# Second LayerNorm applied and de-quantised by ScalarE, rounded by a conversion to int8, with its steps for batches 2 and 3 ahead of the convolution

**Trace summary.** One profiled execution on the slowest core, in us unless ns is written; L12 is line 12 of the kernel. 1 busy time (PEld: TensorE's weight loads), 2 busy tenths in 40 slices (PEclk: granted clock), 3 DMA queues, 4 the chain that ended last, 5 costly groups with the idle time before them and its releaser, 6 DMA issues.

```text
span 74.3 us, 1492 instructions; the slowest of 8 cores (72.2 to 74.3 us)
## 1 busy us (share of the span) xinstructions
PE 64.6 (87%) x542; PEld 48.7 (66%) x542; DVE 52.0 (70%) x150; ACT 36.9 (50%) x83; POOL 25.2 (34%) x40
## 2 busy tenths in 40 slices
PE   4999999899999999999999999959889989278620
PEld 2375564999978889889678667827677663165500
DVE  1040367699900557889997599999997999999740
ACT  3401007950629972553099637987869873204000
POOL 7800046294597000302032035143222225902500
PEclk9999999999999999999999999999999999999999
DMA  1799999994000000000000000000000000000033
GB/s 11 228 190 206 275 310 344 349 304 135 10 0 0 0 0 9 0 0 4 0 0 9 0 0 4 0 0 0 0 9 0 0 0 0 0 0 0 1 75 76
DMA packets 3137, 4.74 MB, mean 64 GB/s; under 512 B 229, under 2 KB 2041, under 8 KB 3131
## 3 DMA queue, kind: packets, MB, share of 16 engines
q1 hardware_dynamic: 2892, 4.49, 21.6%
q10 hardware_dynamic: 239, 0.16, 0.9%
HBM read 4.37 MB, written 0.28 MB: 63 GB/s over the span
## 4 chain that ended last, share of the span: by engine, by line
PE 58%; DVE 29%; issue 4%; ACT 3%; POOL 1%; DVEq 1%
PE pair L275 14%; PE pair L223 7%; PE pair L229 7%; PE pair L247 5%; PE pair L290 5%; PE pair L255 5%; DVE sl L773 4%; PE pair L345 3%; DVE hq L816 3%; PE pair L303 3%; PE pair L273 3%; DVE sl L777 2%; PE pair L390 2%; DVE sl L787 2%; DVE u L809 2%
## 5 line engine op out<-in xcount | busy, mean ns | idle before, releaser
L223 PE MATMUL pair<-idle 128*128 128x512 bf16 x44 | 15.7, 432 | 0.9 <-DVE idle L824 0.9
L275 PE MATMUL pair<-k,qblk 128*128 128x69 f32 x80 | 12.3, 288 | 0.0
L345 PE MATMUL pair<-xdT,w 128*128 128x138 f32 x64 | 10.8, 291 | 1.8 <-DVE sl L777 0.9
L345 PEld LDWEIGHTS pair<-xdT,w 128*128 128x128 f32 x64 | 9.3, 190 | 4.0 <-DVE sl L777 2.3
L275 PEld LDWEIGHTS pair<-k,qblk 128*128 128x128 f32 x80 | 11.6, 192 | 0.0
L949 POOL TENSOR_TENSOR qblk<-q,small 128x552 f32<-128x552 f32 x6 | 7.5, 1274 | 3.2 <-ACT q L489 3.2
L696 DVE TENSOR_REDUCE mx<-pair 128x5 f32<-128x345 f32 x8 | 4.1, 510 | 5.8 <-PE pair L275 5.8
L528 ACT ACTIVATE sl<-pair,small,taps_w 128x138 f32<-128x138 f32 x16 | 7.1, 461 | 1.6 <-PE pair L345 1.6
L273 PE MATMUL pair<-causal,rows 69*128 69x69 bf16 x40 | 7.9, 198 | 0.0
L957 POOL TENSOR_TENSOR h<-att,yb 69x256 f32<-69x256 f32 x4 | 2.9, 723 | 13.3 <-DVE att L713 13.2
L223 PEld LDWEIGHTS pair<-idle 128*128 128x128 bf16 x44 | 4.6, 109 | 3.9 <-issue 1.7
(11 more groups left out here) (92 smaller groups left out, 123.3 us busy)
## 6 DMA issues: line engine op xcount, KB each, us to landing
xin<-in_x SPq DMA_DIRECT2D x4, 256.0 KB, 5.3
w<-in_w1T SPq DMA_DIRECT2D x1, 1024.0 KB, 11.3
w<-in_w2T SPq DMA_DIRECT2D x1, 1024.0 KB, 14.1
wqk<-in_wqkT SPq DMA_DIRECT2D x1, 512.0 KB, 7.9
wv<-in_wvT SPq DMA_DIRECT2D x1, 256.0 KB, 9.2
fb<-in_bands SPq DMA_DIRECT2D x1, 181.5 KB
big<-in_late SPq DMA_DIRECT2D x1, 162.5 KB, 8.0
out<-res SPq DMA_DIRECT2D x1, 128.0 KB
```

Source lines behind the costliest of these rows:

```text
L223: pe.matmul(bank[at], idle[:].broadcast_to((P, P)), idle[:].broadcast_to((P, 512)), start=True, stop=True, skip_group_check=True)
L275: mm = pe.matmul(bk[:, c * T:(c + 1) * T], qblk[:, m, j, c * P:(c + 1) * P], k[:, m, tok(j)], start=False, stop=c == QC - 1, skip_group_ch ...
L345: mm = pe.matmul(bank[FFN_BANKS[n % len(FFN_BANKS)]][:, 0:width(g)], w1[:, c, m * P:(m + 1) * P], xdT[:, c, toks(g)], start=c == 0, stop=c ...
```

**Timings so far.**

| what | value |
| --- | --- |
| time, median of 3 runs | 76.59 us (76.43 to 76.66) |
| time of the profiled execution | 76.21 us |
| its span on the slowest core | 74.3 us |
| TensorE busy (matmul) | 64.6 us, 87% |
| VectorE busy | 52.0 us, 70% |
| ScalarE busy | 36.9 us, 50% |
| GpSimd busy | 25.2 us, 34% |

**Computes.**

```python
h = _L0_tok_ref(x, L0_tok_h0)                    # two wavelet low-pass levels: 256 -> 131 -> 69 tokens
h = h + _L0_attn_ref(_layernorm(h), W, b)        # 16 heads, causal
h = h + _L0_ffn_ref(_layernorm(h), w1, conv_w, conv_b, w2)

def act_quant(x):                                # per token
    scale = 127.0 / jnp.clip(jnp.max(jnp.abs(x), axis=-1, keepdims=True), 1e-05)
    return jnp.clip(jnp.round(x * scale), -128, 127) / scale
# ffn: h = act_quant(x) @ ternary(w1).T; depthwise conv of 3 taps over tokens; silu; act_quant(h) @ ternary(w2).T
```

**Change tried.** The subtraction and scaling of the second LayerNorm move from VectorE to ScalarE, with a new small VectorE instruction that makes the shift (minus mean over deviation). VectorE multiplies by the quantisation scale and writes int8, in place of adding a large constant; ScalarE multiplies the integers by the step. The entries are placed anew in the lists of VectorE, ScalarE and TensorE.

```diff
@@ -119,7 +119,8 @@
         am = sb("am", [T, B])
         amc = sb("amc", [T, B])
         asc = sb("asc", [T, B])
-        xs = sb("xs", [T, B, C])
+        h_sh = sb("h_sh", [T, B])
+        xs = sb("xs", [T, B, C], mybir.dt.int8)
         xd = sb("xd", [T, B, C])
         xdT = sb("xdT", [P, CK, W])
@@ -446,10 +447,13 @@
                 keep_clock(1, 0)
             keep_clock(3, 0)
             turn_xd(2)
-            for m in range(4, FK):
+            for m in range(4, 6):
                 hidden(0, m)
                 keep_clock(1, 0)
             turn_xd(3)
+            for m in range(6, FK):
+                hidden(0, m)
+                keep_clock(1, 0)
             for m in range(6):
                 hidden(1, m)
                 keep_clock(1, 0)
@@ -508,6 +512,16 @@
                 if j >= 2:
                     act.wait_ge(o_pe, j - 1)
                 act.copy(oT[:, j % 2].rearrange("p a t -> p (a t)"), bank[0][:, 0:W]).then_inc(oT_kept, 1)
+
+            def second_norm(j):
+
+                act.wait_ge(h_shift, j + 1)
+                act.activation(x2[:, j], h1[:, j], ACT.Identity, bias=h_sh[:, j:j + 1], scale=h_rs[:, j:j + 1]).then_inc(x2_done, 1)
+
+            def unquantise(j):
+
+                act.wait_ge(xs_done, j + 1)
+                act.activation(xd[:, j], xs[:, j], ACT.Copy, scale=amc[:, j:j + 1]).then_inc(xd_done, 1)
 
             def keep_xd(j):
@@ -596,6 +610,8 @@
                 exponentials(n)
                 if n == UNITS - 2:
                     keep_o(n // NT - 1)
+                    unquantise(0)
+                    second_norm(1)
                     continue
                 if n == UNITS - 1:
                     keep_xd(0)
@@ -604,6 +620,7 @@
                     keep_o(n // NT - 1)
                 if n == UNITS // 2:
                     keep_v(1)
+                    second_norm(0)
                 if n == 3:
                     sign_weights(0, 0)
                 if n == 4:
@@ -611,23 +628,30 @@
                 if n == 5:
                     sign_weights(1, 0)
             keep_o(B - 1)
+            unquantise(1)
             keep_xd(1)
             sign_weights(1, 1)
+            second_norm(2)
             act.activation(unused[:], ones[0:1, 0:1], ACT.Silu)
-            for m in range(4):
-                middle_tap(0, m)
-                if m % 2:
-                    right_tap(0, m // 2)
+            middle_tap(0, 0)
+            middle_tap(0, 1)
+            right_tap(0, 0)
+            second_norm(3)
+            unquantise(2)
+            middle_tap(0, 2)
+            middle_tap(0, 3)
+            right_tap(0, 1)
             keep_xd(2)
             silu(0, 0)
+            unquantise(3)
             middle_tap(0, 4)
             middle_tap(0, 5)
             right_tap(0, 2)
+            keep_xd(3)
             silu(0, 1)
             middle_tap(0, 6)
             middle_tap(0, 7)
             right_tap(0, 3)
-            keep_xd(3)
             silu(0, 2)
             middle_tap(1, 0)
             middle_tap(1, 1)
@@ -664,11 +688,6 @@
                 dve.wait_ge(counted, j + 1)
                 dve.tensor_scalar(ve[:, j:j + 1], mv[:, j, 1:2], EPS, None, ALU.add).then_inc(var_ready, 1)
 
-            def normalise(dst, src, mv, rs, ready, done, j):
-
-                dve.wait_ge(ready, j + 1)
-                dve.tensor_scalar(dst[:, j], src, mv[:, j, 0:1], rs[:, j:j + 1], ALU.subtract, ALU.mult).then_inc(done, 1)
-
             def first_stats(j):
 
                 stats(bank[j][0:T, 0:C], y_st, y_mv, y_ve, y_stat, y_mean, y_pe, y_var, j)
@@ -717,9 +736,13 @@
 
                 stats(h1[:, j], h_st, h_mv, h_ve, h_stat, h_mean, h1_done, h_var, j)
 
-            def second_norm(j):
-
-                normalise(x2, h1[:, j], h_mv, h_rs, h_rstd, x2_done, j)
+            def second_shift(j):
+
+                dve.wait_ge(h_rstd, j + 1)
+                dve.tensor_scalar(h_sh[:, j:j + 1], h_mv[:, j, 0:1], h_rs[:, j:j + 1], -1.0, ALU.mult, ALU.mult).then_inc(h_shift, 1)
+
+            def second_max(j):
+
                 dve.wait_ge(x2_done, j + 1)
                 dve.tensor_reduce(am[:, j:j + 1], x2[:, j], AX_X, ALU.max, apply_absolute_value=True).then_inc(x2_max, 1)
@@ -731,9 +754,7 @@
                 dve.wait_ge(a_clip, j + 1)
                 dve.reciprocal(asc[:, one], amc[:, one]).then_inc(a_scale, 1)
                 dve.wait_ge(a_scale, j + 1)
-                dve.tensor_scalar(xs[:, j], x2[:, j], asc[:, one], MAGIC, ALU.mult, ALU.add).then_inc(xs_done, 1)
-                dve.wait_ge(xs_done, j + 1)
-                dve.tensor_scalar(xd[:, j], xs[:, j], MAGIC, amc[:, one], ALU.subtract, ALU.mult).then_inc(xd_done, 1)
+                dve.tensor_scalar(xs[:, j], x2[:, j], asc[:, one], None, ALU.mult).then_inc(xs_done, 1)
 
             def absolute():
@@ -862,28 +883,32 @@
             largest(5)
             second_stats(0)
             shift(5)
+            second_shift(0)
             scale_weights(1, 0)
-            scale_weights(1, 1)
-            second_norm(0)
             largest(6)
+            second_max(0)
             attended(1)
             shift(6)
             quantise(0)
             second_stats(1)
             largest(7)
             shift(7)
-            second_norm(1)
+            second_shift(1)
+            scale_weights(1, 1)
+            second_max(1)
             attended(2)
             quantise(1)
             second_stats(2)
             attended(3)
-            second_norm(2)
+            second_shift(2)
+            second_stats(3)
+            second_max(2)
             quantise(2)
-            second_stats(3)
+            second_shift(3)
             side_taps(0, 0)
-            second_norm(3)
+            second_max(3)
+            quantise(3)
             side_taps(0, 1)
-            quantise(3)
             side_taps(0, 2)
             side_taps(0, 3)
             running_max(0, 0)
```

More of the change, by code:

```diff
@@ L161, in build @@
         oT_pe, oT_kept, o_pe, o_rinv, o_att = sem("oT_pe"), sem("oT_kept"), sem("o_pe"), sem("o_rinv"), sem("o_att")
-        h1_done, h_stat, h_mean, h_var, h_rstd = sem("h1_done"), sem("h_stat"), sem("h_mean"), sem("h_var"), sem("h_rstd")
+        h1_done, h_stat, h_mean, h_var, h_rstd, h_shift = sem("h1_done"), sem("h_stat"), sem("h_mean"), sem("h_var"), sem("h_rstd"), sem("h_shift")
         x2_done, x2_max, a_clip, a_scale = sem("x2_done"), sem("x2_max"), sem("a_clip"), sem("a_scale")
```

**Forecast.** The prediction took lists kept in order to bound the kernel where the change acts; 1.25 (attention) + 0.5 (norm ahead of the table load) + 0.7 (convolution) = 2.45 us slower, so 79.0 us, range 77.2 to 80.4 us.

**After the run.** Run time went up by 4.1%.

The changed kernel takes 79.75 us (median; 79.02 to 79.96), the kernel before took 76.62 us in the same session: a ratio of 1.041, with a 95% interval of 1.037 to 1.046. It is 3.1 us slower, inside the predicted range of 77.2 to 80.4 us. The profiled execution took 79.66 us, its span on the slowest core (core 3; before, core 7) is 77.8 us.

The account below looks back on a forecast made before the run.

Parts of the forecast that it names:

- Where VectorE would wait, and how long the attention would be put back: At second_max(0), VectorE waits for ScalarE's norm behind the copy of v; the attention ends 1.2 to 1.3 us later.
- The sum of the copy, the norm and the maximum: Ahead of VectorE's attended(1): 0.58 us for the copy, about 0.5 for the norm, 0.4 for the maximum.
- The clock of TensorE: In the attention behind VectorE's wait: the prediction had no term for a change of TensorE's clock.
- The norm ahead of the table load: Batch 2's norm on ScalarE, ahead of the 1.28 us table load: 0.5 us added up to the first middle tap.
- The convolution: From first middle tap to group 1's first tap: three more ScalarE passes (1.4 us), idle time partly recovered, 0.7 us added.

**Why the prediction was right in its time, and where its steps missed.**

The main cause of the 3.1 us is one entry that stands too late in an engine's list. The changed kernel lets ScalarE make the second LayerNorm of batch 0 behind its copy of v (the values of the attention), for which it idles 3.17 us, while VectorE's maximum, which needs that norm, stands ahead of work that the last unit of the attention waits for. VectorE waited 2.61 us there. With the norm put ahead of the copy and nothing else altered, the kernel took 76.85 us against 76.61 us for the kernel before; with that wait alone built into the kernel before, it took 79.71 us. The wait is enough for a loss of this size, and without it the loss is all but gone.

- **Where VectorE would wait, and how long the attention would be put back.** The prediction said 1.2 to 1.3 us. The last transposition of the scores started 1.12 us later behind the copy (4.98 in place of 3.86 us). The sum of the copy, the norm and the maximum held: 1.46 us from the start of the copy to VectorE's next entry, where the prediction had 1.5. The norm alone took 0.60 us in place of 0.5, but it started 0.49 us behind the copy's start and not 0.58.
- **The clock of TensorE.** This step was missing, and it is the largest miss. The prediction treated the delay as a shift of everything behind it, with TensorE as fast as before. But the wait left TensorE idle for 1.14 us, and on four of the eight cores of the profiled execution the granted clock then fell to 0.50 for some 3 to 7 us: on the slowest core the rest of the attention took 6.95 us, where it took 4.10 on a core of the same execution whose clock held, and 3.99 before. With four matmuls whose result is not used put into the wait, the clock stayed at 1.0 on all cores through the attention and the convolution's first group, and the kernel took 77.75 us (76.52 to 78.27), so about 2 of the 3.1 us go with the clock. The page TensorE: Matmul & The Clock Gate of the Trainium skill ("What's actually happening") has a clock of two levels, 1.2 and 2.4 GHz, set by how busy the array has lately been; the 0.50 of the slow cores agrees with the lower level. Why four cores kept their clock with the same wait to 0.01 us, no run here tells.
- **The norm ahead of the table load.** The prediction added 0.5 us up to the first middle tap; the stretch from ScalarE's copy of batch 1's turned input (`keep_xd(1)`) to that tap grew from 2.74 to 3.23 us, by 0.49.
- **The convolution.** Here the sum had the wrong sign: 0.7 us added, 0.72 us won (6.43 in place of 7.15 us between the first middle taps of the two groups, and 6.42 or 6.43 in each run that kept the new division of work). The prediction counted the three passes that ScalarE gets, 1.4 us by its count (1.56 as measured), and set them against ScalarE's own idle time, which it did not expect to be recovered in full. It left out what that idle time waited for. In the kernel before, TensorE waited 0.90 us for VectorE's taps and 0.65 us for the copy of batch 3's quantised input in this stretch, and ScalarE for TensorE behind it. In the kernel after, both waits are gone: VectorE has less to do here (4.38 in place of 6.65 us), and batch 3 is ready before group 0 ends. TensorE has one wait of 1.2 us for ScalarE's de-quantisation in their place, but ScalarE's own list sets the pace now: it is busy for the whole 6.43 us, where it was busy for 5.78 of 7.15, and the stretch is no shorter on core 0, where TensorE's wait is 0.5 us. No run takes the waits of the kernel before away one by one, so this account is read from the traces. It fits them that the kernel before with the stall built in, where TensorE's first of the two waits is 0.5 us or none, took 6.72 or 6.73 us for the stretch.

The stretch in the kernel before, core 7, and in the kernel after, core 3:

```profile
core 7: us, PE busy (x) PEld busy (x) DVE busy (x) ACT busy (x) POOL busy (x), PEclk, DMA share, GB/s
47.79:54.94 7.15, 5.54 (x37) 4.20 (x36) 6.65 (x24) 5.78 (x18) 2.24 (x5) 1.00 0.01 2
```

```profile
core 3: us, PE busy (x) PEld busy (x) DVE busy (x) ACT busy (x) POOL busy (x), PEclk, DMA share, GB/s
51.47:57.90 6.43, 5.09 (x34) 3.58 (x33) 4.38 (x17) 6.43 (x21) 1.32 (x3) 1.00 0.00 0
```

The waits of TensorE between 34 and 60 us show the exchange. In the kernel before, core 7 (who waited, for what: us in total, times, longest):

```profile
PE pair L345 <- DVE sl L777: 0.9, 1, 0.9
PE pair L345 <- ACT xdT L515: 0.6, 1, 0.6
PE pair L290 <- DVE sc L704: 0.2, 1, 0.2
```

In the kernel after, core 3:

```profile
PE pair L327 <- ACT xd L524: 1.2, 1, 1.2
PE pair L291 <- DVE sc L723: 1.1, 1, 1.1
```

That the total came out near is luck: the two misses point in opposite directions, about 2 us of clock that was not counted against 1.4 us between a loss of 0.7 and a gain of 0.7. Without the clock and with the convolution right, the prediction's own terms would have given 76.6 + 1.25 + 0.5 - 0.7 = 77.65 us; the kernel with the clock held took 77.75 us.

What the change is worth without its accident is told by the run with the norm ahead of the copy: next to nothing. Counted from the copy of v on the slowest core, it won 0.72 us in the convolution and lost 0.49 us ahead of the first tap, 0.30 us at the end of the attention and 0.15 us in the tail, which makes a loss of 0.22 us, against 0.24 us between the medians (76.85 and 76.61 us). Of the seven runs of the kernel before one took 75.29 us, 1.1 us less than the next; against that one alone the loss would be 1.6 us, and it has no trace that could tell why it was short. ScalarE is no cheaper place for this work: its norm took 0.59 us and its de-quantisation 0.50 us, where VectorE took 0.40 (0.56 in the mean) and 0.35 us. The page ScalarE: Activation LUTs of the Trainium skill ("What ACT_TABLE_LOAD costs") gives 186 ns and 0.833 ns for each element of an activation, with about 93 ns for each scalar operand read from memory; an estimate by it for 256 elements is 0.585 us with two such operands and 0.49 us with one, and this trace agrees. The same page ("Table sets: the hidden batching unit") has identity and copy in every set of tables, and the trace agrees again: the norms and de-quantisations on either side of the switch to Silu brought no further load of 1.28 us.

**What to carry to other kernels.**

When work moves to another engine, look up what its consumer's list has behind it and what the producer's list has ahead of it: the cost is not the pass but the longest wait that it is queued behind, here 2.61 us for a norm of 0.6 us, and swapping two lines took it back. Ask of every new wait on the path of TensorE whether the clock survives it, and price the matmuls behind it at the lower level too, since the slowest core sets the time. And before adding a pass to an engine's idle time, read what ended that idle time: if it is the engine from which the work is taken, as with ScalarE's 1.37 us of idle time in the convolution here, the idle time can go away together with the work.

**What the runs showed of the hardware.**

In one profiled execution of each kernel, a wait of 1.14 us on TensorE, with dense work before and behind it, was followed by a low granted clock on four cores of eight, one of 1.52 us on all eight, and one of 0.16 us on none; with four matmuls whose result is not used in place of the gap of 1.14 us there was none either. VectorE's multiplication took the same 0.35 us (in three of four batches; 0.43 in the mean) whether it wrote 69x256 elements as int8 or, with the added constant, as fp32, and ScalarE read the int8 tile directly (0.50 us for the pass with one scale).
